# A selective state-space mixer: decay factors in a ring of three in SBUF, input products written in place into two PSUM tiles, softplus pieces and gates at other steps

## What was changed

The decay factors go to a ring of three tiles in SBUF, so ScalarE waits for the scan three steps back. The ring of three input products in SBUF goes away; PSUM has two tiles for the spread B, and the product overwrites its own tile. `spread_b(s)` therefore waits for `scan(s-2)`, where it waited for `inputs(s-1)`. GpSimd's softplus pieces go to every second step, those of the second channel block into the first steps of their own batch. The first batch's gates go behind its first steps, on ScalarE and TensorE. Some items move by one to three steps.

```diff
-    XT, PX, HS, HC, CS = 3, 3, 3, 3, 4
+    FIRST, SECOND = (22, 24, 26, 28), (1, 3, 5, 7)
+    XT, PA, PB, HS, HC, CS = 3, 3, 2, 3, 3, 4
...
-        px = sb("m_px", [P, PX, CTX], F32)
+        pa = sb("m_pa", [P, PA, CTX], F32)
...
-        pa = ctx.enter_context(nc.psum_tensor("m_pa", [P, CTX], F32))
-        pb = ctx.enter_context(nc.psum_tensor("m_pb", [P, CTX], F32))
+        pb = ctx.enter_context(nc.psum_tensor("m_pb", [P, PB, CTX], F32))
...
 # SyncE
-                    if k == 12 and b > 0:
+                    if k == 14 and b > 0:
                         store(b - 1)
...
 # GpSimd
-            for part in range(4):
-                softplus(0, 1, part)
...
-                    if b + 1 < BATCH and 22 <= k < 26:
-                        softplus(b + 1, 0, k - 22)
-                    if b + 1 < BATCH and 26 <= k < 30:
-                        softplus(b + 1, 1, k - 26)
+                    if b + 1 < BATCH and k in FIRST:
+                        softplus(b + 1, 0, FIRST.index(k))
+                    if k in SECOND:
+                        softplus(b, 1, SECOND.index(k))
...
 # ScalarE: step
-                if s:
-                    act.wait_ge(scan_done, s)
-                act.activation(pa[:, :], dt[:, b % 2, c, :], ACT.Exp, ...).then_inc(a_done, 1)
+                if s >= PA:
+                    act.wait_ge(scan_done, s - PA + 1)
+                act.activation(pa[:, s % PA, :], dt[:, b % 2, c, :], ACT.Exp, ...).then_inc(a_done, 1)
...
 # ScalarE: ahead, every item one step later, the second softplus at 26 to 28 (was 23 to 25), the gates at 30, 31 (were 27, 29)
-            for k in range(3, STEPS):
+            for k in range(4, 30):
                 ahead(0, k)
             act.wait_ge(set_ok, 5)
             for b in range(BATCH):
                 for k in range(STEPS):
                     step(STEPS * b + k)
+                    if b == 0 and k in (1, 2):
+                        ahead(0, 29 + k)
...
 # TensorE: spread_b
-                if s:
-                    pe.wait_ge(px_done, s)
+                if s >= PB:
+                    pe.wait_ge(scan_done, s - PB + 1)
                 for half in range(HALVES):
-                    m = pe.matmul(pb[:, half_of(half)], sl[...], xs[...], start=True, stop=True)
+                    m = pe.matmul(pb[:, s % PB, half_of(half)], sl[...], xs[...], start=True, stop=True)
...
 # TensorE: ahead, the gate projections at 26, 29 (were 24, 28)
-            for k in range(STEPS):
+            for k in range(26):
...
             spread_b(0)
             spread_b(1)
+            for k in range(26, STEPS):
+                ahead(0, k)
...
 # VectorE: inputs
-                if s >= PX:
-                    dve.wait_ge(scan_done, s - PX + 1)
-                dve.tensor_tensor(px[:, s % PX, :], pb[:, :], dtx[:, b % 2, c, :], ALU.mult).then_inc(px_done, 1)
+                dve.tensor_tensor(pb[:, s % PB, :], pb[:, s % PB, :], dtx[:, b % 2, c, :], ALU.mult).then_inc(px_done, 1)
...
 # VectorE: scan
-                dve.tensor_tensor_scan(hs[:, s % HS, :], pa[:, :], px[:, s % PX, :], 0.0, ALU.mult, ALU.add).then_inc(scan_done, 1)
+                dve.tensor_tensor_scan(hs[:, s % HS, :], pa[:, s % PA, :], pb[:, s % PB, :], 0.0, ALU.mult, ALU.add).then_inc(scan_done, 1)
...
 # VectorE: behind
-                elif k == 10:
+                elif k == 12:
                     normed(b)
```

More of the change, by code:

```diff
@@ L1219, in state_space @@
         w_raw, taps_raw, mix_raw = hc[:, 0, 0:2 * NB * P], hc[:, 1, :], hc[:, 2, :]
-        wd_raw = px[:, 0, 0:NB * P]
+        wd_raw = pa[:, 0, 0:NB * P]
         sel_raw = hs[:, 0:2, :]
@@ L1333, in step @@
                     act.wait_ge(dtx_ok[c], b + 1)
-                if s:
-                    act.wait_ge(scan_done, s)
-                act.activation(pa[:, :], dt[:, b % 2, c, :], ACT.Exp, scale=av[:, c * NS + n:c * NS + n + 1]).then_inc(a_done, 1)
+                if s >= PA:
+                    act.wait_ge(scan_done, s - PA + 1)
+                act.activation(pa[:, s % PA, :], dt[:, b % 2, c, :], ACT.Exp, scale=av[:, c * NS + n:c * NS + n + 1]).then_inc(a_done, 1)
             def tokens_hi(b, half):
@@ L1396, in ahead @@
             def ahead(b, k):
-                if k in (1, 2):
-                    tokens_hi(b, k - 1)
-                elif k == 9:
+                if k in (2, 3):
+                    tokens_hi(b, k - 2)
+                elif k == 10:
                     gated_input(b, 0)
                     exp_table()
-                elif k == 13:
+                elif k == 14:
                     gated_input(b, 1)
                     exp_table()
[L1405 to L1411, removed]
+                elif k in (17, 18):
+                    projected(b, k - 17)
+                elif 21 <= k < 24:
+                    softplus(b, 0, k - 21)
+                elif 26 <= k < 29:
+                    softplus(b, 1, k - 26)
+                elif k == 30:
                     gate(b, 0)
                     exp_table()
-                elif k == 29:
+                elif k == 31:
                     gate(b, 1)
                     exp_table()
-            for k in range(3):
+            for k in range(4):
                 ahead(0, k)
@@ L1514, in spread_b @@
                     pe.wait_ge(xs_lo, HALVES * (b + 1))
-                if s:
-                    pe.wait_ge(px_done, s)
+                if s >= PB:
+                    pe.wait_ge(scan_done, s - PB + 1)
                 for half in range(HALVES):
-                    m = pe.matmul(pb[:, half_of(half)], sl[:, n * P:(n + 1) * P], xs[:, b % 2, half_of(half)], start=True, stop=True)
+                    m = pe.matmul(pb[:, s % PB, half_of(half)], sl[:, n * P:(n + 1) * P], xs[:, b % 2, half_of(half)], start=True, stop=True)
                 m.then_inc(b_done, 1)
@@ L1545, in ahead @@
                     widen(b, 1)
-                elif k == 24:
+                elif k == 26:
                     project_z(b, 0)
-                elif k == 28:
+                elif k == 29:
                     project_z(b, 1)
             pe.wait_ge(id_in, 16)
-            for k in range(STEPS):
+            for k in range(26):
                 if k == 6:
```

## The computation

```python
xz = x @ in_proj_w.T;  x_inner, z = jnp.split(xz, 2, axis=-1)
x_conv = silu(causal_conv(x_inner, width=4) + conv_b)
dt_lr, B, C = split(x_conv @ x_proj_w.T)           # 8, 16, 16
dt = softplus(dt_lr @ dt_proj_w.T + dt_proj_b)
dA  = exp(dt[:, :, None] * -exp(A_log))            # per token, channel, state
dBx = (dt * x_conv)[:, :, None] * B[:, None, :]
h = dA[t] * h + dBx[t];  y[t] = h @ C[t]           # scan over the tokens
out = ((y + x_conv * D_param) * silu(z)) @ out_proj_w.T
```

## Baseline

| quantity | value |
|---|---|
| median of three runs | 2161.88 us |
| the profiled execution, its own time | 2161.82 us |
| its span in the profile | 2160.0 us |
| first and last start of a scan | 1526.3 us, 2038.9 us |
| scan L1645, VectorE | 128 x 2288 ns |
| input product L1638, VectorE | 128 x 1200 ns |
| read-out L1307, GpSimd | 128 x 2369 ns |
| decay factors L1336, ScalarE | 128 x 1119 ns |
| VectorE busy, 1780 to 1820 us | 39.21 of 40 us |
| TensorE busy, 1980 to 2000 us | 14.27 of 20 us, granted clock 1.00 |

### Its profile

The page is one execution under the profiler, slowest core; times in us unless marked ns, Lnnn a source line. Parts: engine busy times, 40 slices in busy tenths (PEclk is TensorE's granted clock), DMA queues, the critical chain, the costliest instruction groups (busy, mean ns, idle before and its releaser), DMA issues. The chain is left out here.

```text
span 2160.0 us, 32210 instructions
## 1 busy us (share of the span) xinstructions
PE 1929.2 (89%) x10866; PEld 1146.3 (53%) x10866; DVE 1381.6 (64%) x1732; ACT 934.2 (43%) x1136; POOL 1289.4 (60%) x847
## 2 busy tenths in 40 slices
PE   6999999999999999999969999994787878886657
PEld 3555555555555555555547887872443434332347
DVE  5656666566665666666624444432788989899875
ACT  2454554554545545455433323224555463542231
POOL 2777777777777777777742222220668586685552
PEclk9999999999999999999988999997799999999975
DMA  2211010110111101101111121103233433433210
GB/s 91 98 45 44 29 44 34 44 44 29 44 38 40 44 29 44 47 31 44 54 47 63 49 97 49 53 5 128 88 137 127 142 122 127 146 131 134 98 59 30
DMA packets 49431, 148.36 MB, mean 69 GB/s; under 512 B 6305, under 2 KB 7329, under 8 KB 47969
## 3 DMA queue, kind: packets, MB, share of 16 engines
q1 hardware_dynamic: 49376, 147.68, 19.8%
HBM read 124.33 MB, written 23.33 MB: 68 GB/s over the span
## 5 line engine op out<-in xcount | busy, mean ns | idle before, releaser
L315 POOL TENSOR_TENSOR a_acc<-a_acc,a_e 128x1024 f32<-128x1024 f32 (+3 forms) x256 | 502.0, 1961 | 88.3 <-ACT a_e L373 76.3
L373 ACT ACTIVATE a_e<-a_ps 128x1024 f32<-128x1024 f32 (+3 forms) x384 | 345.9, 918 | 339.1 <-PE a_ps L489 184.6
L1307 POOL TENSOR_TENSOR m_hc<-m_hs,m_cs 128x1024 f32<-128x1024 f32 x128 | 302.8, 2369 | 155.3 <-DVE m_hs L1645 140.1
L504 PE MATMUL a_po<-a_e,a_v 128*64 128x512 f32 (+3 forms) x1536 | 334.6, 549 | 0.7 <-ACT a_e L373 0.5
L1645 DVE TENSOR_TENSOR_SCAN m_hs<-m_pa,m_px 128x1024 f32<-128x1024 f32 x128 | 292.9, 2288 | 32.6 <-issue 18.8
L315 POOL TENSOR_TENSOR a_acc<-a_e 128x1024 f32<-128x1024 f32 x64 | 153.2, 2394 | 226.4 <-ACT a_e L373 226.4
L575 DVE TENSOR_REDUCE a_part<-a_ps 128x2 f32<-128x1024 f32 (+3 forms) x256 | 252.2, 1017 | 55.0 <-PE a_ps L458 54.9
L1530 PE MATMUL m_py<-m_hc,m_idf 128*128 128x512 f32 x512 | 253.6, 620 | 6.4 <-POOL m_hc L1307 6.2
L1336 ACT ACTIVATE m_pa<-m_dt,m_av 128x1024 f32<-128x1024 f32 x128 | 143.2, 1119 | 263.8 <-DVE m_hs L1645 263.7
L1518 PE MATMUL m_pb<-m_xs,m_sl 128*128 128x512 f32 x256 | 100.7, 477 | 99.0 <-DVE m_px L1638 98.7
L504 PEld LDWEIGHTS a_po<-a_e,a_v 128*64 128x64 f32 x1536 | 95.8, 136 | 166.9 <-issue 109.8
(11 more groups left out here) (200 smaller groups left out, 3435.3 us busy)
## 6 DMA issues: line engine op xcount, KB each, us to landing
m_cs<-readout_rows SPq DMA_DIRECT2D x128, 512.0 KB, 3.7
a_xb<-in_xT SPq DMA_DIRECT2D x32, 512.0 KB, 4.1
attended<-a_ots SPq DMA_DIRECT2D x64, 256.0 KB, 2.0
f_ot<-attended SPq DMA_DIRECT2D x8, 2048.0 KB, 8.0
a_w<-in_wpk SPq DMA_DIRECT2D x32, 257.0 KB, 2.7
a_e<-in_xT SPq DMA_DIRECT2D x4, 512.0 KB, 7.9
f_xt<-in_x_tok SPq DMA_DIRECT2D x8, 256.0 KB, 7.9
f_raw<-in_w_hid SPq DMA_DIRECT2D x2, 1024.0 KB, 8.7
```

The lines of the kernel that those rows point to most:

```text
L315: pool.tensor_tensor(acc[:, c, :, lo:BANK], before[:, :, lo:BANK], e[:, slot, :, lo:BANK], ALU.add).then_inc(add_done, 1)
L373: act.activation(e[:, slot, :, lo:BANK], ps[:, at, :, lo:BANK], ACT.Exp).then_inc(s_free, 1)
L504: m = pe.matmul(po[h * DK:(h + 1) * DK, lo:BANK], v[:, slot, j, h * DK:(h + 1) * DK], e[:, exp_no(0, c, j) % ESLOTS, h, lo:BANK], start=(j ...
L1307: pool.tensor_tensor(hc[:, s % HC, :], hs[:, s % HS, :], cs[:, s % CS, :], ALU.mult).then_inc(hc_done, 1)
```

## Measured

The kernel now needs 3.8% more time.

The changed kernel takes 2245.64 us (median of six runs, 2242.38 to 2248.19) against 2161.73 us: a ratio of 1.0385, 95% interval 1.0372 to 1.0399. It is 83.9 us slower. The span of the profiled execution went from 2160.0 to 2242.9 us, by 82.9.

A forecast was written before the change was run, and what follows sets the result against it. The prediction took VectorE to bound the mixer, at 3.53 us per step. Its terms summed as 2162 + 96 + 18 - 19 - 8 = 2249 us, range 2222 to 2295.

The forecast's parts named there:

- a step closes to scan, hand-over, spread, hand-over, product: Each of the mixer's 128 steps becomes a closed chain of about 4.3 us, 0.75 us more per step, +96 us.
- a convolution or a mix that outlasts the loop: TensorE's other work behind the spread lasts longer than VectorE's closed step, about 1 us in some 18 steps, +18 us.
- the ring of decay factors: In the mixer's steps, several decay tiles end the scan's waits behind a late exponential, 18.8 us, entered as -19 us.
- an earlier first scan: At the mixer's start, the first scan no longer waits for batch 0's gates, which gives back about 8 us.
- The route to the other side: The spread stays hidden after all: a step of 3.35 us, about 2110 us in all; chance of faster 0.03.
- A low clock for the whole mixer: The spread takes 1.22 us where the clock is low; throughout the mixer this adds some 60 us, held for unlikely.

## Review

### Why the prediction was right

The main cause: the change made the spreading of B, which had run hidden under the scan, wait for that scan, and VectorE's next instruction waits for the spread. VectorE's wait for it went from 6.8 to 125.4 us in the 128 steps, and the time rose from 2161.73 to 2245.64 us (ratio 1.0385, 1.0372 to 1.0399). With only the order of VectorE's product and scan exchanged, and everything else of the change in place, the wait was 3.1 us and the time 2159.51 us. With the product in place and the single decay tile moved to SBUF, and nothing else of the change, the kernel took 2280.31 us.

Point by point:

- The forecast said that a step closes to scan, hand-over, spread, hand-over, product, about 4.3 us instead of 3.53. It is 4.25: the wait is 0.82 to 0.84 us in a quiet step. This was right, and so was the reason: with two tiles and work in place, reading ahead by one product uses up both tiles. Its terms add up to 4.32 us; it left out that the scan starts 0.09 us before the product's recorded end. The rise of 0.72 us makes 92 us in 128 steps, where it put 96.
- It put 18 us, as 1 us in some 18 steps, on a convolution or a mix that outlasts the loop. The waits above the quiet step's do come to 18 us (125.4 less the longest, 4.7, at the start, less 125 x 0.82), but in part the size was luck. Six steps with a convolution half waited about 1.56 us, which makes 4.4 of it, and no mix shows. Some 13 us fall on sixteen steps in which TensorE ran wholly or partly at its lower clock, with 0.50 to 0.74 granted on average in front of the product (it was 1.00 in the six with a convolution): 8.7 us in seven steps with the x_conv * D_param matmuls, which waited 1.57 to 2.57 us, and 4.1 us in nine steps that waited 1.06 to 1.31 us. In the eighth step with those matmuls the granted clock was 1.00, and the wait 0.83 us.
- It gave the ring of decay factors 19 us back. The waits behind late exponentials, 18.8 us, are gone after the change. That the ring did it alone was only argued: the moves with the old single tile already cut them to 8.7 us, and no run has the ring by itself.
- It gave 8 us to an earlier first scan. The first scan did start 8.3 us earlier, but this term was too large: the next product waited 4.7 us, since TensorE has batch 0's second gate projection in front of the spread that this product needs. The second scan is only 3.7 us earlier (1526.08 against 1529.79 us).
- It left out three smaller things that nearly cancel. With the norm at its later place, VectorE no longer waits 8.9 us for GpSimd's power. The gating waits 4.6 us for TensorE instead of 0.5, and adding the norm's epsilon takes 6.6 us instead of 2.4.
- The route to the other side, a spread that stays hidden, is what the exchanged order did, and not what the change did. It gave a step of 3.45 us, near the 3.35 named, but 2159.51 us in all and not 2110, since other items then wait without a product to cover them.
- A low clock for the whole mixer, which it put at 60 us and held for unlikely, did not come: 0.94 granted over the steps, against 0.95. But the low stretches that the kernel before had hidden became part of the loss, the 13 us above, and the forecast had no term for them, only a range that leaned upward.

The prediction, 2249 us against the measured 2245.64, was right in its mechanism and its largest term; that it came within 4 us owes something to the second point. The moved items, which fill most of the diff, measured as nothing on the old buffers: 2163.52 against 2163.24 us.

### What to carry to other kernels

Count the tiles of a ring against how far the consumer reads ahead in its own fixed order: work in place lengthens a tile's life to its last reader, and a ring of two with one product made ahead leaves the producer no time to refill. When an engine bounds a loop, ask of each new wait on another engine whether the next instruction in its queue needs the answer. If it does, exchange the two instructions before you buy another buffer, and then look at what the exchange leaves exposed: here it gave back the whole loss, but left the kernel only 0.2% below the time before the change (2159.51 against 2163.24 us).

### What the runs showed of the hardware

VectorE's scan with both operands in SBUF and GpSimd's multiply, which reads two tiles in SBUF, did not run at once. With the product in an SBUF ring beside the decay factors the scan took 3.20 us on average instead of 2.28, and the multiply 3.08 instead of 2.37; a scan that began during a multiply ended 2.15 us after it. With one operand in PSUM both ran side by side at 2.28 and 2.37 us. The Trainium skill's page SBUF — State Buffer says this in its section on the two separate sides: a VectorE operation with two SBUF inputs and a GpSimd operation that reads SBUF exclude each other for a whole instruction. The traces here agree, with the 2.15 us above.

A small VectorE tensor_scalar also waited for GpSimd: adding the norm's epsilon over 128x8 values took 0.17 us when GpSimd was idle and up to 2.2 us when one of its multiplies was running. The kernel after, around one of them:

```profile
1711.89 2.41 POOL L1300 TENSOR_TENSOR m_dtx<-m_dt,m_xc 128x1024 f32<-128x1024 f32 x1
1712.12 2.21 DVE L1622 TENSOR_SCALAR m_ve<-m_mv 128x8 f32<-128x8 f32 x1
```

It ends with GpSimd's multiply, at 1714.3 us. In the kernel before, such an addition that began later in a multiply ended with it as well, after 0.82 us. So its time depends on where in the multiply it falls: the three of these in the steps took 2.4 us together before and 6.6 after. The moves alone did not change it, 0.77 to 0.82 us each; it came with the other timing of the steps.
